# Pairwise dot products of 64 features: ScalarE packs nine upper rows, and units of 32 batches are loaded as 1 MB

### Which function is being tuned?

```python
gram = jnp.einsum('bfd,bgd->bfg', x, x)      # x: (2048, 64, 128)
return gram[:, _IU, _JU]                     # np.triu_indices(64, k=1)
```

### What was edited?

A unit becomes 32 batches, loaded as 1 MB with 8 KB runs (the very first in two pieces), in 4 slots. It is transposed in two parts of eight features, each in two halves, and its grams in two parts of 16 batches. ScalarE packs the first nine upper rows of each store in five pieces, placed between its moves: two pieces after the third unit behind the store's last, two after the fourth, one after the fifth. GpSimd packs the other rows and waits for ScalarE's before it stores. In the last store ScalarE packs the lower rows of both groups, and GpSimd only the remaining upper rows of the first.

```diff
-    FPP = 8
+    FPP = 16
+    TB = FPP // 2
+    PARTS = 2
-    PAIRS = UB // 2
-    GU = BLK // PAIRS
+    PAIRS = UB // 2 // PARTS
+    GP = BLK // PAIRS
+    GU = GP // PARTS
-    XS, TS, XTS, GS, QS = 8, 4, 4, 4, 2
+    XS, XTS, GS, QS = 4, 2, 4, 2
+    FIRST = rows_of(0, 0, 9)
+    REST = rows_of(0, 9, HF)
+    MIXED = [piece for pair in zip(REST, LOWER) for piece in pair] + LOWER[len(REST):]
+    FIRST_AT = {2: (0, 1), 3: (2, 3), 4: (4,)}
...
# gpsimd
-                pack(pool, nc.gpsimd.tensor_copy, packed, n * NP if n else None, s, 0, SG, BOTH, 2)
+                pack(pool, nc.gpsimd.tensor_copy, packed, n * NP, s, 0, SG, MIXED)
                 pool.wait_ge(packed, (n + 1) * NP)
+                pool.wait_ge(packed_first, (n + 1) * NF)
...
# tensor: transposes of a unit
+                for part in range(2):
...
+                    if not first:
+                        pe.wait_ge(moved, 4 * (turn * PBODY + k - 1) + 2 * part + 2)
+                    for t in range(TB):
+                        c = (part * TB + t) * D
+                        for half in range(2):
+                            p0 = half * HP
+                            last = nc.tensor.transpose(xt_ps[:, half, part, t, :], x_sb[p0:p0 + HP, k % XS, c:c + D],
+                                                       ident[p0:p0 + HP, p0:p0 + HP])
...
# scalar
+            def pack_first(turn, n, g1, only=None):
...
+                act.wait_ge(padded, 1)
+                act.wait_ge(swapped, (turn * QS + n) * SG + g1)
+                if not (known(turn) and turn + n // QS == 0):
+                    act.wait_ge(stored[n % QS], 64 * (turn + n // QS))
+                pack(act, nc.scalar.copy, packed_first, (turn * QS + n) * NF, n % QS, 0, g1, FIRST, only)
             def body(turn):
                 for k in range(BODY):
+                    move_unit(turn, k)
+                    for behind, only in FIRST_AT.items():
+                        if k % SU == behind % SU:
+                            pack_first(turn, k // SU - 1 - behind // SU, SG, only)
...
+            pack(act, nc.scalar.copy, packed_low[0], 0, s, 0, 1, LOWER)
+            pack_first(t, s, 1)
             act.wait_ge(swapped, GROUPS)
+            pack(act, nc.scalar.copy, packed_low[1], 0, s, 1, 2, LOWER)
```

More of the change, by code:

```diff
@@ L34, in build @@
     PBODY = 2 * GU
-    STEP = TS // 2
     PTURNS = UNITS // PBODY
-    assert BODY % XS == BODY % XTS == PBODY % XS == PBODY % XTS == PBODY % GS == 2 * PBODY % TS == 0
-    assert PBODY % STEP == 0
+    assert BODY % XS == BODY % XTS == PBODY % XS == PBODY % XTS == PARTS * PBODY % GS == 0
     assert UNITS == TURNS * BODY == PTURNS * PBODY
@@ L44, in build, with rows_of @@
     SQ = HF * F + HF
[L48 to L51, removed]
+    def rows_of(half, first, end):
+        return [(half, i, min(2, end - i)) for i in range(first, end, 2)]
+    UPPER = rows_of(0, 0, HF - 2) + [(0, HF - 2, 1), (0, HF - 1, 1)]
+    LOWER = rows_of(1, 0, HF - 2) + [(1, HF - 2, 1)]
+    FIRST = rows_of(0, 0, 9)
+    REST = rows_of(0, 9, HF)
+    MIXED = [piece for pair in zip(REST, LOWER) for piece in pair] + LOWER[len(REST):]
+    NF, NP = len(FIRST), len(MIXED)
+    FIRST_AT = {2: (0, 1), 3: (2, 3), 4: (4,)}
     x_units = x.rearrange("(u b) (g t) d -> u (b g) (t d)", b=UB, t=FPP)
@@ L70, in build @@
         ident = sb("ident", [P, P])
-        xt_ps = ctx.enter_context(nc.psum_tensor("xt_ps", [P, TS, FPP, HP], fp32))
+        xt_ps = ctx.enter_context(nc.psum_tensor("xt_ps", [P, 2, 2, TB, HP], fp32))
         gram_ps = ctx.enter_context(nc.psum_tensor("gram_ps", [P, GS, F, PAIRS], fp32))
@@ L77, in build @@
         loaded = [sem(f"loaded{s}") for s in range(XS)]
+        loaded_head = sem("loaded_head")
         begun = sem("begun")
@@ L84, in build @@
         packed = sem("packed")
+        packed_first = sem("packed_first")
         packed_up = sem("packed_up")
-        packed_low = sem("packed_low")
+        packed_low = [sem(f"packed_low{a}") for a in range(SG)]
         stored = [sem(f"stored{s}") for s in range(QS)]
@@ L106, in store_half, with pack @@
                               rows[q0:q0 + BLK, s, g0:g1, :]).then_inc(done, 16)
-        def pack(eng, copy, done, before, s, g0, g1, pieces, apart):
+        def pack(eng, copy, done, before, s, g0, g1, pieces, only=None):
             for n, (half, i, count) in enumerate(pieces):
+                if only is not None and n not in only:
+                    continue
                 rows, j0 = ((upper, 0), (lower, HF))[half]
[L112 to L115, removed]
+                same = [m for m in range(n) if pieces[m][0] == half]
+                if same:
+                    eng.wait_ge(done, before + same[-1] + 1)
                 width = F - 1 - j0 - i
@@ L144, in _ @@
             pool.wait_ge(stored[QS - 1], (TURNS - 1) * 64)
-            pack(pool, nc.gpsimd.tensor_copy, packed, (STORES - 1) * NP, QS - 1, 0, SG - 1, BOTH, 2)
+            pack(pool, nc.gpsimd.tensor_copy, packed, (STORES - 1) * NP, QS - 1, 0, SG - 1, REST)
         @block.sync
@@ L150, in body @@
                 for k in range(BODY):
+                    if known(turn) and turn * BODY + k == 0:
+                        c = TB * D
+                        sp.dma_start(x_sb[:, 0, 0:c], x_units[0, :, 0:c]).then_inc(loaded_head, 16)
+                        sp.dma_start(x_sb[:, 0, c:], x_units[0, :, c:]).then_inc(loaded[0], 16)
+                        continue
                     if not (known(turn) and k < XS):
-                        sp.wait_ge(transposed, 2 * (turn * BODY + k - XS + 1))
+                        sp.wait_ge(transposed, 4 * (turn * BODY + k - XS + 1))
                     sp.dma_start(x_sb[:, k % XS, :], x_units[turn * BODY + k]).then_inc(loaded[k % XS], 16)
@@ L158, in _ @@
             t, s = TURNS - 1, QS - 1
[L159 to L163, removed]
+            sp.wait_ge(packed_low[0], len(LOWER))
+            store_half(sp, stored_last, t, s, 0, 1, 1)
+            sp.wait_ge(packed, (STORES - 1) * NP + len(REST))
+            sp.wait_ge(packed_first, STORES * NF)
+            store_half(sp, stored_last, t, s, 0, 1, 0)
+            sp.wait_ge(packed_low[1], len(LOWER))
+            store_half(sp, stored_last, t, s, 1, 2, 1)
             sp.wait_ge(packed_up, len(UPPER))
-            store_half(sp, stored_last, t, s, SG - 1, SG, 0)
+            store_half(sp, stored_last, t, s, 1, 2, 0)
             for s in range(QS):
@@ L172, in transpose_unit @@
             def transpose_unit(turn, k):
[L173 to L184, removed]
@@ L186, in gram_unit @@
-            def gram_unit(turn, k):
[L187 to L195, removed]
@@ L197, in body @@
-            def body(turn):
[L198 to L203, removed]
+                first = known(turn) and turn * PBODY + k == 0
+                for part in range(2):
+                    if first and part == 0:
+                        pe.wait_ge(loaded_head, 16)
+                    elif first or part == 0:
+                        pe.wait_ge(loaded[k % XS], 16 * (turn * (PBODY // XS) + k // XS + 1))
+                    if not first:
+                        pe.wait_ge(moved, 4 * (turn * PBODY + k - 1) + 2 * part + 2)
+                    pe.sem_inc(begun, 1)
+                    for t in range(TB):
[4 more added lines that the diff above has]
+                                                       ident[p0:p0 + HP, p0:p0 + HP])
+                            if t == TB - 1:
+                                last.then_inc(transposed, 1)
@@ new lines, in gram_unit @@
+            def gram_unit(turn, k):
+                pe.wait_ge(moved, 4 * (turn * PBODY + k + 1))
+                for part in range(PARTS):
+                    n = k * PARTS + part
+                    if not (known(turn) and turn * PBODY * PARTS + n < GS):
+                        pe.wait_ge(evicted, turn * PBODY * PARTS + n - GS + 1)
+                    for m in range(PAIRS):
+                        for h in range(2):
+                            c = (2 * (part * PAIRS + m) + h) * F
+                            xb = xt_sb[:, k % XTS, c:c + F]
+                            last = nc.tensor.matmul(gram_ps[h * F:(h + 1) * F, n % GS, :, m], xb, xb,
+                                                    start=True, stop=True)
+                    last.then_inc(grams, 1)
@@ L205, in _ @@
+            def body(turn):
+                for k in range(PBODY):
+                    transpose_unit(turn, k)
+                    if not (known(turn) and turn * PBODY + k == 0):
+                        gram_unit(turn, k - 1)
             pe.wait_ge(ident_ready, 1)
@@ L208, in _, with move_unit @@
                 body(turn)
-            for k in range(PBODY - STEP, PBODY):
-                gram_unit(PTURNS - 1, k)
+            gram_unit(PTURNS - 1, PBODY - 1)
         @block.scalar
         def _(act):
[L214 to L219, removed]
+            def move_unit(turn, k):
```

(47 more changed lines are left out.)

### Where does the old version spend its time?

The page is one execution under the profiler, slowest core; times in us unless marked ns, Lnnn a source line. Parts: engine busy times, 40 slices in busy tenths (PEclk is TensorE's granted clock), DMA queues, the critical chain, the costliest instruction groups (busy, mean ns, idle before and its releaser), DMA issues.

```text
span 250.9 us, 14953 instructions
## 1 busy us (share of the span) xinstructions
PE 207.2 (83%) x6144; PEld 197.2 (79%) x6144; DVE 162.4 (65%) x178; ACT 137.0 (55%) x273; POOL 211.6 (84%) x594
## 2 busy tenths in 40 slices
PE   2896979999999999999999999999899898910000
PEld 2795879999999999999999999999899797900000
DVE  0064767777777777777684958668493929489600
ACT  3563636666666666666666666666646664505000
POOL 1000498999999999999999999999999999999990
PEclk9999999999999999999999999999999999985555
DMA  6999869999999999999999999999999997051335
GB/s 255 415 411 363 289 237 314 363 413 377 413 393 408 386 415 418 393 414 398 415 388 415 393 409 404 415 407 405 407 348 404 368 408 200 3 128 36 81 85 165
DMA packets 22671, 83.80 MB, mean 334 GB/s; under 512 B 3137, under 2 KB 3745, under 8 KB 22657
## 3 DMA queue, kind: packets, MB, share of 16 engines
q1 hardware_dynamic: 18816, 68.15, 69.3%
q0 software_dynamic: 3840, 15.49, 18.9%
HBM read 67.11 MB, written 16.52 MB: 333 GB/s over the span
## 4 chain that ended last, share of the span: by engine, by line
POOL 78%; PE 11%; issue 4%; DMA 3%; DVE 1%; SPq 0%; POOLq 0%
POOL upper L122 45%; POOL lower L122 22%; POOL out L105 11%; PE gram_ps L193 7%; PE xt_ps L180 4%; DMA x_sb<-x 3%; DVE square L253 1%; SPq L153 0%; DVE gram_sb L244 0%; POOLq L57 0%
## 5 line engine op out<-in xcount | busy, mean ns | idle before, releaser
L219 ACT COPY xt_sb<-xt_ps 128x512 f32<-128x512 f32 x256 | 131.8, 599 | 84.1 <-PE xt_ps L180 84.1
L122 POOL COPY upper<-square 128x252 f32<-128x252 f32 (+20 forms) x272 | 133.4, 491 | 27.7 <-DVE square L253 27.7
L193 PE MATMUL gram_ps<-xt_sb 128*64 128x64 f32 x4096 | 134.7, 224 | 5.1 <-DVE gram_sb L244 3.4
L193 PEld LDWEIGHTS gram_ps<-xt_sb 128*64 128x64 f32 x4096 | 125.7, 139 | 9.9 <-DVE gram_sb L244 3.9
L244 DVE COPY gram_sb<-gram_ps 128x512 f32<-128x512 f32 x128 | 82.3, 675 | 44.1 <-PE gram_ps L193 44.1
L253 DVE STREAM_TRANSPOSE square<-gram_sb 128x2048 f32<-128x2048 f32 x32 | 74.0, 2312 | 28.9 <-POOL upper L122 27.6
L180 PE MATMUL xt_ps<-ident,x_sb 64*128 64x64 f32 x2048 | 80.4, 229 | 7.9 <-DMA x_sb<-x 5.6
L180 PEld LDWEIGHTS xt_ps<-ident,x_sb 64*128 64x128 f32 x2048 | 71.5, 142 | 12.9 <-issue 8.5
L122 POOL COPY lower<-square 128x124 f32<-128x124 f32 (+19 forms) x256 | 73.4, 287 | 0.0
L105 POOL DMA_DIRECT2D out<-upper x30 | 16.1, 540 | 4.7 <-POOL upper L122 4.4
L105 POOL DMA_DIRECT2D out<-lower x30 | 16.1, 541 | 0.0
## 6 DMA issues: line engine op xcount, KB each, us to landing
x_sb<-x SPq DMA_DIRECT2D x128, 512.0 KB, 7.2
out<-upper POOLq DMA_DIRECT2D x30, 380.0 KB, 6.1
out<-lower POOLq DMA_DIRECT2D x30, 124.0 KB, 7.1
out<-upper SPq DMA_DIRECT2D x4, 190.0 KB, 2.4
out<-lower SPq DMA_DIRECT2D x4, 62.0 KB, 1.9
```

The costliest lines, as they stand in the source:

```text
L122: copy(dst, src).then_inc(done, 1)
L193: last = nc.tensor.matmul(gram_ps[h * F:(h + 1) * F, k % GS, :, m], xb, xb, start=True, stop=True)
L219: nc.scalar.copy(dst, xt_ps[:, (2 * k + half) % TS, :, :].rearrange("d t c -> d c t")).then_inc(moved, 1)
```

### What were the times without the change?

| what | before |
|---|---|
| time, median of 3 runs | 252.48 us (252.46 to 252.58) |
| profiled execution: time, span | 252.72 us, 250.9 us |
| TensorE busy, matmuls | 207.2 us, 6144 |
| VectorE busy | 162.4 us; 32 block transposes of 2312 ns |
| ScalarE busy | 137.0 us; 256 moves of 599 ns |
| GpSimd busy | 211.6 us; 60 DMA issues of 540 ns |
| chain that ended last | GpSimd 78%, TensorE 11% |
| loads | 128 of 512 KB, 7.2 us from issue to landing |

### What was predicted before the run?

TensorE, at 12.6 us a store, was to bound the kernel and end near 215 us; 3.5, 8.4 and about 2.5 us behind it give a span near 230 us, and 1.8 us more gives 232 us, range 226 to 239.

### Did it help?

Change in run time: -7.6%.

| what | before | after |
|---|---|---|
| time, median of 4 runs | 252.53 us (252.46 to 252.72) | 233.53 us (232.64 to 233.84) |
| ratio, 95% interval | | 0.9242 (0.9219 to 0.9264) |
| profiled execution: time, span | 252.72, 250.9 us | 232.64, 230.8 us |
| GpSimd busy | 211.6 us | 172.9 us |
| ScalarE busy | 137.0 us | 179.2 us |

The ratios in this document leave out executions more than 1.5% above the fastest of the same kernel: one of the packing alone (237.31 us) and one of the whole change (233.52 us).

A forecast was written before the change was run, and what follows sets the result against it.

The forecast's parts named there:

- Before the change, GpSimd sets the pace: In the kernel before, GpSimd takes 13.83 us a store, uninterrupted from the second store on, with TensorE close behind.
- About 2.5 us come off GpSimd's work for a store: GpSimd's packing loses 531 of 2016 columns, 26%, bringing its store from 13.83 to about 11.3 us.
- TensorE takes over at 12.6 us a store and ends near 215 us: TensorE's 384 matmuls a store at 30.5 a microsecond set the end; 4729 left at 60 us take 155 us.
- ScalarE's pieces fit between its moves, at some 0.45 us each: Five pieces a store, at most two per 1.15 us idle gap in each TensorE round; the moves should hardly slip.
- The slower outcome that the prediction allowed for: ScalarE's pieces wait some 2.5 us each store for a transpose or store, stopping TensorE: near 256 us; chance of slower 0.04.
- Supply of loads is tight: DMA engines are busy throughout at 402 GB/s; TensorE's free pace with its stores needs about 415.
- 14.4 us from TensorE's end to the end of the span: After TensorE: last eviction and transpose 3.5 us, VectorE's last pack 8.4 us, a last store of about 2.5 us.

The follow-up runs named there:

- the packing alone: Against the kernel before, only the packing divided as after, units and 512 KB loads as before: 234.44 us, ratio 0.9258; again beside the whole change, 233.99 us.

### Why was the prediction right?

The prediction gave 232 us (226 to 239); 233.53 us were measured. The main cause is that GpSimd, which needed 13.83 us for each store of 128 batches and set the pace, was relieved to below the 12.70 us that TensorE needs. The steps of the prediction:

- **Before the change, GpSimd sets the pace.** Shown. With the packing divided as after the change, but units and loads as before, the kernel took 0.9258 of the time before (0.9207 to 0.9310); with the units and 1 MB loads alone, 0.9990 (0.9956 to 1.0024). Before, GpSimd fell behind TensorE from store to store, so that 30.7 us were left after TensorE's end; after the change there were 14.1. GpSimd issues the fifteenth of the 16 stores at 218.22 us instead of 234.93, which is 16.7 us earlier, and 1.13 us a store over 15 stores make about as much (17 us). The other 3.4 of the 20.1 us of span lie behind that issue, where the last store is divided anew: the old kernel with that new division alone took 248.79 us (0.9832, 0.9786 to 0.9878), 4.2 us less than before.
- **About 2.5 us come off GpSimd's work for a store.** Measured 2.1: its packing took 9.33 us after, and about 11.4 before (13.83 less four issues of 0.54 us and a wait of 0.29 us). Too large by 0.4 us, without effect: with its waits taken off, GpSimd's store is 11.4 us, still below TensorE's.
- **TensorE takes over at 12.6 us a store and ends near 215 us.** Measured 12.70 and 216.7 us; it was busy without a break from 60 to 200 us. The end moves with what happens before 60 us: by then TensorE had issued 1407 matmuls in this execution, and 1481 in another of the same kernel, which then needed the same 12.70 us a store and ended at 214.1 us.
- **ScalarE's pieces fit between its moves, at some 0.45 us each.** The conclusion held, the size was off: the five pieces have 252 down to 110 columns and took 668 down to 416 ns. The first pair takes 1.34 us, which fills the whole gap; the moves still start 0.8 us after the transposes begin, as elsewhere. The slower outcome that the prediction allowed for, near 256 us with ScalarE waiting at its pieces in each store, did not come: ScalarE was idle for 1.2 us in all before its 80 pieces. For a ScalarE activation with immediate scale and bias the Trainium skill, "ScalarE: Activation LUTs", section "What ACT_TABLE_LOAD costs", has 186 ns and 0.833 ns a column, which makes an estimate of 613 ns for 512 columns and 396 ns for 252. The moves of 512 columns from PSUM agree (600 ns); the packing copies, whose SBUF source has its elements 128 bytes apart, do not (668 ns at 252 columns), and the measurement decides. No run separates the source from the spacing.
- **Supply of loads is tight.** It was enough: 411 to 414 GB/s from 60 to 200 us, and after the first 10 us TensorE waited for no load. With the packing division and the old 512 KB loads it waited a little, from 150 us on; the larger loads were worth 1.7 us there (232.33 us against 233.99), and nothing while GpSimd set the pace.
- **14.4 us from TensorE's end to the end of the span.** Measured 14.1, by another path and partly by luck. The prediction added 3.5 us for the last eviction and transpose, 8.4 us for VectorE's last pack and 2.5 us for the last store. The transpose ended 3.1 us after TensorE. VectorE then packed for only 5.8 us; of its 8.4 us before, 3.7 had been one copy, which now took 0.3. ScalarE's queue ended later, at 226.6 us against 225.6, 6.8 us after the transpose: it had to pack the first group's lower and nine upper rows before the second group's lower rows. From there to the end of the span it was 4.2 us, not 2.5. The pack was taken too long by 1.6 us and the store too short by 1.7, and the two nearly cancel.

The terms of the prediction add up to 231.2 us, which two roundings made 232.

### What carries over to other kernels?

When one engine's work per period is longer than all others', the gain of relieving it stops at the second longest: compare the two periods before cutting, here 13.83 and 12.70 us. The gain can show far from where it is earned: GpSimd's delay, 1.13 us a store, was visible mainly as work left at the end, where 16.6 of the 20.1 us came off. A gap in another engine's queue can take the moved work if its pieces fit and their waits are over when they are reached; here ScalarE's 80 pieces waited 1.2 us in all.

### What did the runs show of the hardware that was not expected?

VectorE's first copy of the last group took 3657 ns before and 306 ns after, with the same shape, as the groups by shape of the two kernels show:

```profile
L122 DVE COPY upper<-square 128x126 f32<-128x126 f32 x1 | 3.7, 3657 | 0.1
```

```profile
L136 DVE COPY upper<-square 128x126 f32<-128x126 f32 x1 | 0.3, 306 | 0.1
```

Before, GpSimd was in the middle of a pack when VectorE began (227.9 us); after, GpSimd was issuing a store (218.22 to 220.34 us) when VectorE began at 219.88 us, and began to pack only later. Two more kernels kept GpSimd's long packs ahead of the last store, the one with only the larger units and loads and the one with only the new division of the last store; there the copy took 3567 and 3559 ns. The Trainium skill, "SBUF — State Buffer", section "Who interferes with whom", says that a VectorE instruction in a two-port mode and GpSimd contend for a shared port pair: whoever issues first has it for the whole instruction, and the other is blocked. The order of the two engines at this first copy fits that, if the copy works in such a mode, which no run shows. The length does not follow from one instruction: the 3.6 us are longer than any one GpSimd copy of that time (0.2 to 0.5 us). And VectorE's 16 other copies, which ran largely beside GpSimd's packing too, took 0.2 to 0.5 us before and 0.2 to 0.4 us after. No run isolated it, and the cause stays open.

ScalarE's packing copies cost more a column than its moves: the change's copies took 668 ns at 252 columns and 416 ns at 110, which gives 1.8 ns a column, where a move's whole 600 ns over 512 columns is 1.2.
